# Cross attention that keeps the best 64 keys: no picking instruction, values in four parts, a ring of six turned tiles, another order on ScalarE

## Chip, core and metric

One core of a Trainium2 chip runs the whole program in one launch. The metric is the device time of that launch in microseconds. The program is a decoder of four layers with three sublayers each; the change touches one sublayer, the cross attention of layer 1, which computes its attention in one long stage.

## What is computed

For 4 batches, 16 heads, 512 queries and 1601 keys of width 16: scores, of which each query keeps its 64 largest, a softmax over these, and the product with the values.

```python
def _topk_softmax(scores, k):
    B, H, L, S = scores.shape
    flat = scores.reshape(-1, S)
    vals, idx = jax.lax.top_k(flat, k)
    p = jax.nn.softmax(vals, axis=-1)
    rows = jnp.arange(flat.shape[0])[:, None]
    attn = jnp.zeros_like(flat).at[rows, idx].set(p)
    return attn.reshape(B, H, L, S)
```

Queries, keys and values come from x and the context by two products each (256 to 128 to 256, called low and then k, q or v).

## The kernel before

The stage `best_keys_stage` goes through 256 tiles, one for each batch, head and block of 128 queries, four blocks to a head. Each engine has its own list of instructions, written out by loops over n, and carries it out in order; semaphores tie the engines together. For tile n:

- TensorE (`scores`, line 1061) writes scores of 128x1601 into the PSUM banks 0 to 3. There is one such place, so scores(n) wait until the exponentials of n-1 have been taken from it (`exp_ready`).
- VectorE (`segment`, `rounds`, lines 1226 to 1258) takes the 8 largest of each of 17 segments, and from these candidates in rounds of maximum and replacement the 8 largest of all (`first_round`, then `take_maximum` writes `negmax`) and so on to the 64th. The segments of tile n+1 stand among the rounds k = 5 to 12 of tile n, ahead of `negmax` of n+1. `edge` is a bound from the candidates, from which the exact one is found.
- ScalarE takes the exponentials with `negmax` (line 1194), into a ring of four. `count_below` (line 1166) takes the exponential of `edge` and the signs against it, with a count read from the accumulator (`balance`). `check` (line 1179) takes the signs against the exact bound (`kept_signs`).
- GpSimd multiplies exponentials and signs: `below` (line 989), then `keep` (line 982), which writes `probs`. It also splits keys and queries into three bf16 parts (`divide`, line 969).
- VectorE (`selection`, line 1260) takes the maximum of `below`, picks with `pick_last` by the count which of the 8 is the last kept, and makes the `bound` from it, among the rounds k = 1 to 3.
- TensorE (`turn`, line 1077) turns the probabilities in two halves of 8 and 5 blocks through the same two PSUM banks: each half waits until ScalarE has copied the one before (`copy_turned`, line 1156, waits seen as `turned_copied`). After four tiles `values` (line 1089) multiplies all 13 blocks of four tiles with the values of the head, ScalarE copies the output, TensorE turns it, VectorE normalises it (`keep_output`).

What sets the order are the loops: TensorE's loop n is scores(n), an output's turn, values, turn(n-4) with both halves, and made pieces; ScalarE's loop n is exponentials(n), count_below(n-1), made pieces, the copy of the first half of n-3, check(n-2), the copy of its second half. With LAG = 3, TensorE's loop (line 1111) has:

```python
            for n in range(N + LAG + 3):
                if n < N:
                    scores(n)
...
                if 0 <= n - 1 - LAG < N:
                    turn(n - 1 - LAG)
```

Pieces of keys, queries and values of the batches ("made pieces": `turn_ctx`, `turn_x`, `low_k`, `low_v`, `low_q`, `k`, `q`, `v`) are made ahead of the loop (`beginning`) or one in a tile during it (`during`); for the values of batch 0 it is five in a tile. SyncE stores the split keys and queries to DRAM and loads them, stacked, for two heads at a time.

Of the kernel before, what the change touches and what calls it, by code (L numbers as in the profile page):

```python
# [16 lines left out]
P = 128  # L17
# [775 lines left out]
TOP, BEST_SCALE = 64, 0.25  # L793


def best_keys_stage(core, ctx_in, best, up, down, bq, bk, bv, v, bufs):
# [9 lines left out]
    LAG, EXPS = 3, best.exps.shape[1]  # L806
# [9 lines left out]
    halves = [(0, 8), (8, MT - 8)]  # L816
    CHUNKS = [(c, min(4, MT - c)) for c in range(0, MT, 4)]
    chunk = lambda c: slice(c * BANK, min(M, (c + 1) * BANK))
# [3 lines left out]
    def keys_first(b, fs):  # L822
        out = []
        for c in range(len(CHUNKS)):
            out += [("turn_ctx", b, c, 0), ("turn_ctx", b, c, 1), ("low_k", b, c)] + [("k", b, f, c) for f in fs]
        return out

    def values_after(b):
        out = []
        for c, (t, n) in enumerate(CHUNKS):  # L830
            out += [("low_v", b, c)] + [("v", b, t + i) for i in range(n)]
        return out

    beginning = [("turn_x", 0, 0), ("turn_x", 0, 1), ("low_q", 0), ("q", 0, 0)] + keys_first(0, (0,))
    during = {}

    for c in range(len(CHUNKS)):
        during[c] = [("k", 0, 1, c)]
    for i, name in enumerate(values_after(0)):
        during.setdefault(4 + i // 5, []).append(name)  # L840
    during[TT + LAG + 2] = [("q", 0, 1)]
    for b in range(1, B):
        for i, name in enumerate([("turn_x", b, 0), ("turn_x", b, 1), ("low_q", b), ("q", b, 0), ("q", b, 1)] + keys_first(b, (0, 1)) + values_after(b)):
            during.setdefault(PER * (b - 1) + 12 + i, []).append(name)
    heads_out = {TT * (i + 1) + LAG + 1: i for i in range(B * HB - 1)}
# [3 lines left out]
    order = beginning + [name for n in sorted(during) for name in during[n]]  # L849
# [6 lines left out]
    bank_of = {name: core.bank(i % BANKS if i < FIRST else 7) for i, name in enumerate(order)}  # L856

    last_bank, before_in_bank = None, {}
    for i, name in enumerate(beginning):
        before_in_bank[name] = order[i - BANKS] if i >= BANKS else None  # L860
        if i % BANKS == 7:
            last_bank = name
    for n in range(N + LAG + 3):
        if n - 1 in heads_out:
            before_in_bank["output", heads_out[n - 1]] = last_bank
            last_bank = ("output", heads_out[n - 1])
        for name in during.get(n, []):
            before_in_bank[name] = last_bank
            last_bank = name
    before_in_bank["output", B * HB - 1] = last_bank  # L870

    GROUP = 2
    loads = {}
    for g in range(2, N // (TT * GROUP)):
        loads.setdefault(TT * GROUP * (g - 1), []).append(g)
    stored_before = lambda b, f: [split.at[name] for name in [("k", b, f, c) for c in range(len(CHUNKS))] + [("q", b, f)]]

    with stage(nc, "context_loaded_0", "context_loaded_1", "made_ready", "made_copied", "split_step", "stored_0", "stored_1", "v_stored_0", "v_stored_1",
# [8 lines left out]

        @block.sync
        def _(sp):
            chunks_loaded = [0]  # L890

            def load_chunk():
                i = chunks_loaded[0]
                if i >= len(CHUNKS) * B:
                    return
                b, c = divmod(i, len(CHUNKS))
                t, n = CHUNKS[c]
                if i >= 2:

# [47 lines left out]
            for name in beginning:  # L947
                after(name)
# [3031 lines left out]
```

## Time and profile before

| | us |
|---|---|
| median of three runs | 7056.15 |
| lowest, highest | 7056.01, 7058.81 |
| profiled execution | 7064.62 |
| its span | 7062.9 |

| engine | busy us of the span | share |
|---|---|---|
| TensorE (PE) | 5181.2 | 73% |
| VectorE (DVE) | 4230.3 | 60% |
| ScalarE (ACT) | 3156.3 | 45% |
| GpSimd (POOL) | 2504.8 | 36% |

The profile names tiles without their buffer numbers, and a line is that of the kernel before. Records of one engine that follow each other overlap by about 0.1 us, so the step from one start to the next is shorter than a record. The granted clock of TensorE is given as a share of full speed (0.50 is 1.2 GHz, 1.00 is 2.4 GHz). "Idle before" names what ended an engine's wait.

### The profile page before, as it was taken

The numbers are of one execution on the slowest core, as the hardware profiler recorded it, in microseconds if no ns is written. First come the engines' busy times: TensorE is split into PE (matmuls) and PEld (weight loads), VectorE is DVE, ScalarE is ACT, GpSimd is POOL, SyncE is SP. The second block draws the span as 40 slices with busy tenths as digits, with TensorE's granted clock in tenths as the row PEclk, the third lists the DMA queues.
The fourth block names the chain that finished last, engine by engine and source line by source line (L and its number), as shares of the span: only waits on it lengthen the run. The fifth ranks groups of instructions, "written<-read, shape, count | busy, mean of one in ns | idle before, by whom it ended". The sixth has DMA issues, their size and how long they took to land. (4 is left out here: it accounts for less than half of the span.)

```text
span 7062.9 us, 87813 instructions
## 1 busy us (share of the span) xinstructions
PE 5181.2 (73%) x28910; PEld 2821.8 (40%) x28965; DVE 4230.3 (60%) x14153; ACT 3156.3 (45%) x4529; POOL 2504.8 (35%) x1257
## 2 busy tenths in 40 slices
PE   4898899997485666567566655559955476888887
PEld 2444433332243444444444444436653343333324
DVE  3554444444454788888888888851244356666652
ACT  1522122222153677777777777732201231555551
POOL 1001244545102676677677666630011002000000
PEclk7999999998596666676667666669967787999998
DMA  5200000000421110011010000010011513222200
GB/s 107 38 1 0 32 10 10 1 1 2 75 38 48 31 35 21 10 30 23 22 26 20 26 10 10 10 37 1 0 43 37 88 24 72 56 56 35 41 10 25
DMA packets 160758, 205.06 MB, mean 29 GB/s; under 512 B 42599, under 2 KB 142126, under 8 KB 157486
## 3 DMA queue, kind: packets, MB, share of 16 engines
q1 hardware_dynamic: 133294, 157.97, 10.2%
q10 hardware_dynamic: 27008, 41.47, 3.9%
q8 instruction: 231, 3.78, 0.2%
q14 instruction: 225, 1.84, 0.1%
HBM read 143.04 MB, written 55.49 MB: 28 GB/s over the span
## 5 line engine op out<-in xcount | busy, mean ns | idle before, releaser
L1232 DVE MAX8 l_candidates<-psum 128x8 f32<-128x95 f32 (+1 forms) x4352 | 886.8, 248 | 336.9 <-PE psum L1073 336.4
L987 POOL TENSOR_TENSOR l_probs<-l_exps,l_kept_signs 128x1601 f32<-128x1601 f32 x256 | 800.7, 3128 | 498.2 <-ACT l_kept_signs L1183 497.8
L1086 PE MATMUL psum<-ident,l_probs 128*128 128x128 f32 (+1 forms) x3328 | 704.2, 373 | 307.6 <-ACT l_probsT L1163 288.1
L993 POOL TENSOR_TENSOR l_below<-l_exps,l_signs 128x1601 f32<-128x1601 f32 x256 | 801.2, 3130 | 241.7 <-ACT l_signs L1176 238.0
L1073 PE MATMUL psum<-l_ks,l_qs 96*128 96x512 bf16 (+1 forms) x1024 | 364.3, 505 | 537.8 <-ACT l_exps L1194 520.1
L1086 PEld LDWEIGHTS psum<-ident,l_probs 128*128 128x128 f32 (+1 forms) x3328 | 548.8, 194 | 445.8 <-ACT l_probsT L1163 376.2
L1163 ACT ACTIVATE l_probsT<-psum 128x1024 f32<-128x1024 f32 (+1 forms) x512 | 439.4, 858 | 611.8 <-PE psum L1086 611.8
L3811 ACT ACTIVATE l_ring<-psum 128x512 f32<-128x512 f32 (+1 forms) x832 | 468.2, 596 | 315.3 <-PE psum L3750 314.6
L3890 DVE TENSOR_REDUCE l_maxima<-psum 128x2 f32<-128x800 f32 (+1 forms) x512 | 481.5, 987 | 154.4 <-PE psum L3716 152.8
L1914 POOL TENSOR_TENSOR l_sums<-l_sums,l_ring 128x1024 f32<-128x1024 f32 x192 | 450.9, 2349 | 287.3 <-ACT l_ring L2032 285.8
L1263 DVE MAX8 l_next_best<-l_below 128x8 f32<-128x1601 f32 x256 | 465.9, 1820 | 40.3 <-POOL l_below L993 40.3
L2032 ACT ACTIVATE l_ring<-psum 128x1024 f32<-128x1024 f32 (+1 forms) x208 | 213.0, 1024 | 615.6 <-PE psum L1994 615.6
L1194 ACT ACTIVATE l_exps<-psum,l_negmax 128x1601 f32<-128x1601 f32 x256 | 409.8, 1601 | 42.5 <-DVE l_negmax L1224 42.5
L1073 PEld LDWEIGHTS psum<-l_ks,l_qs 96*128 96x128 bf16 x1024 | 107.9, 125 | 796.7 <-ACT l_exps L1194 558.8
L1176 ACT ACTIVATE l_signs<-l_exps,l_edge_exp 128x1601 bf16<-128x1601 f32 x256 | 418.2, 1634 | 8.5
L1183 ACT ACTIVATE l_kept_signs<-l_exps,l_bound 128x1601 bf16<-128x1601 f32 x256 | 416.1, 1625 | 0.0
L2573 ACT ACTIVATE l_ring<-psum 128x512 f32<-128x512 f32 (+1 forms) x480 | 261.1, 567 | 297.6 <-PE psum L2526 291.0
L2619 DVE TENSOR_REDUCE l_maxima<-psum 128x4 f32<-128x1024 f32 (+4 forms) x260 | 268.0, 1057 | 201.1 <-PE psum L2488 194.7
L2094 DVE TENSOR_REDUCE l_maxima<-psum 128x2 f32<-128x802 f32 (+1 forms) x256 | 244.7, 987 | 227.8 <-PE psum L1960 226.0
L3750 PE MATMUL psum<-l_qs,l_ks 99*128 99x512 bf16 (+1 forms) x832 | 315.6, 405 | 77.9 <-ACT l_ring L3811 34.1
L3716 PE MATMUL psum<-l_ks,l_qs 96*128 96x400 bf16 (+1 forms) x1024 | 284.4, 362 | 50.6 <-DVE l_recip L3894 22.5
L1250 DVE MATCH_REPLACE8 l_candidates<-l_first,l_candidates 128x34 f32<-128x34 f32 (+4 forms) x1536 | 319.2, 208 | 0.3
(586 smaller groups left out, 9567.3 us busy)
## 6 DMA issues: line engine op xcount, KB each, us to landing
l_ks<-l_k_parts SPq DMA_DIRECT2D x192, 100.1 KB, 3.2
l_ks<-l_k_parts SPq DMA_DIRECT2D x96, 200.1 KB, 7.1
l_k_parts<-l_parts SPq DMA_DIRECT2D x144, 128.0 KB
l_ks<-l_k_parts ACTq DMA_DIRECT2D x54, 256.0 KB, 8.5
l_q_parts<-l_parts SPq DMA_DIRECT2D x96, 128.0 KB
l_ctx_rows<-ctx_dram SPq DMA_DIRECT2D x8, 1536.0 KB
l_qs<-l_q_parts ACTq DMA_DIRECT2D x36, 256.0 KB, 16.4
l_v_kept<-l_v SPq DMA_DIRECT2D x4, 1872.0 KB, 6.7
```

The source lines that it names most:

```text
L987: pool.tensor_tensor(best.probs[:], best.exps[:, n % EXPS], bufs.kept_signs[:], ALU.mult).then_inc(probs_ready, 1)
L993: pool.tensor_tensor(best.below[:], best.exps[:, n % EXPS], bufs.signs[:], ALU.mult).then_inc(below_ready, 1)
L1073: last = t_.matmul(core.psum[:, chunk(c)], best.qs[0:ROWS, g % 2, h % GROUP, q * P:(q + 1) * P], best.ks[0:ROWS, g % 2, h % GROUP, chunk(c ...
L1086: last = t_.transpose(core.psum[0:r, 4 * BANK + j * P:4 * BANK + (j + 1) * P], best.probs[:, (kt + j) * P:(kt + j) * P + r], core.ident[:])
L1163: nc.scalar.activation(best.probsT[:, kt:kt + count, q * P:(q + 1) * P], core.psum[:, 4 * BANK:4 * BANK + count * P].rearrange("p (k n) -> ...
L1176: nc.scalar.activation(bufs.signs[:], best.exps[:, n % EXPS], ACT.Sign, scale=-1.0 - 2.0 ** -20, bias=bufs.edge_exp[:, n % 2:n % 2 + 1], a ...
L1183: nc.scalar.activation(bufs.kept_signs[:], best.exps[:, n % EXPS], ACT.Sign, bias=bufs.bound[:, n % 2:n % 2 + 1], accum_out=best.wrong[:, ...
L1232: vec.max(bufs.candidates[:, n % 2, i * BEST:(i + 1) * BEST], core.psum[:, c:c + w]).then_inc(segment_step, 1)
L1263: vec.max(bufs.next_best[:], best.below[:]).then_inc(below_taken, 1)
L1914: pool.tensor_tensor(sums[0:r, g % 2], sums[0:r, g % 2], ring[0:r, e % RING], ALU.add).then_inc(summed, 1)
L3811: nc.scalar.activation(ring[0:r, e % RING], core.bank(4 + e % 2)[0:r], ACT.Exp, scale=SCALE).then_inc(exp_ready, 1)
L3890: last = vec.reduce_max(maxima[:, g % 2, q, h, half], bank[:, :, 0:widths[half]], AX.X)
```

## The change

- `pick_last` is gone. A new instruction, `look_beyond`, writes seven numbers behind the 1601 of `below`: 2.0 for each `wanted` that is greater than the count, else 0, so that the eighth largest of the widened row is the last kept key. It stands in round k = 11, `take_below` and `bound_it` in k = 1 and 2.
- `probsT` is a ring of six turned tiles in place of one place for four, `probs` has two places.
- `values` is done in four parts, parts 0 and 1 in one loop of TensorE, 2 and 3 in the next. The output is turned in bank 6.
- TensorE's loop n turns tile n-3 in place of n-4, and its two halves are apart. ScalarE's loop copies the second half of n-4 right behind the exponentials of n, and the first half of n-3 behind `check`.
- The beginning loads all context rows of batch 0 at once and makes its values too; in the loop one made piece at most stands in a tile, and pieces to be split are at least four tiles apart, GpSimd doing one of the four steps of a split in each tile. Context and low products keep one chunk of 512 in place of a whole row, so half of batch 0's keys are made anew from the context in the loop. Keys and queries are loaded for one head at a time.

The diff, cut to its core:

```diff
-    LAG, EXPS = 3, best.exps.shape[1]
+    EXPS, SLOTS = best.exps.shape[1], best.probsT.shape[1]
+
+    EDGE, BOUND, TURN = 1, 2, 3
+    END = N + TURN + 4
...
+    quarters = [range(0, 4), range(4, 7), range(7, 10), range(10, MT)]
...
+    beginning = [("turn_x", 0, 0), ("turn_x", 0, 1), ("low_q", 0), ("turn_ctx", 0, 0, 0), ("turn_ctx", 0, 0, 1), ("q", 0, 0)]
+    for c in range(len(CHUNKS)):
+        beginning += [("low_k", 0, c)] + [("turn_ctx", 0, c + 1, f) for f in range(DT) if c < LAST] + [("k", 0, 0, c)]
+    for c, (t, n) in enumerate(CHUNKS):
+        beginning += [("low_v", 0, c)] + [("v", 0, t + i) for i in range(n)]
...
+    during = spread(1, 0)
+    for p in range(2, PASSES):
+        during.update(spread(p, max(max(during) + 1, PER * (p - 2) + 10)))
...
+    LAST_TURNED = TT - 1 + TURN + 1
...
         @block.gpsimd
...
+            for n in range(N + BOUND):
+                if 0 <= n - EDGE < N:
+                    below(n - EDGE)
+                if 0 <= n - BOUND < N:
+                    keep(n - BOUND)
+                for part in range(PARTS_STEPS):
+                    if n - part in splits_at:
+                        divide(splits_at[n - part], part)
...
         @block.tensor
...
+            def turn(n, i):
+                if i == 0:
+                    pe.wait_ge(probs_ready, n + 1)
+                kt, count = halves[i]
+                e = len(halves) * n + i
+                if e >= 1:
+
+                    pe.wait_ge(turned_copied, e)
...
+            def values_at(n, part):
+
+                i = heads_at(n, LAST_TURNED + part // 2)
+                if i is not None:
+                    values(i, part)
 
             for name in beginning:
                 make(name)
-            for n in range(N + LAG + 3):
+            for n in range(END):
                 if n < N:
                     scores(n)
-                if n - 1 in heads_out:
-                    turn_output(heads_out[n - 1])
-                if n - 2 - LAG >= 0 and (n - 2 - LAG) % TT == TT - 1:
-                    values((n - 2 - LAG) // TT)
-                if 0 <= n - 1 - LAG < N:
-                    turn(n - 1 - LAG)
-                for name in during.get(n, []):
-                    make(name)
-            turn_output(B * HB - 1)
+                if 0 <= n - TURN < N:
+                    turn(n - TURN, 0)
+                values_at(n, 0)
+                values_at(n, 2)
+                if n in during:
+                    make(during[n])
+                if 0 <= n - TURN < N:
+                    turn(n - TURN, 1)
+                values_at(n, 1)
+                values_at(n, 3)
+                i = heads_at(n, LAST_TURNED + 2)
+                if i is not None:
+                    turn_output(i)
...
         @block.scalar
...
-            for n in range(N + LAG + 1):
+            for n in range(END):
                 if n < N:
                     act.wait_ge(maximum_ready, n + 1)
...
                     nc.scalar.activation(best.exps[:, n % EXPS], core.psum[:, 0:M], ACT.Exp, scale=BEST_SCALE,
                                          bias=best.negmax[:, n % 2:n % 2 + 1]).then_inc(exp_ready, 1)
-                if 1 <= n <= N:
-                    count_below(n - 1)
-                for name in during.get(n, []):
-                    copy_made(name)
-                if 0 <= n - LAG < N:
-                    copy_turned(n - LAG, 0)
-                if 2 <= n <= N + 1:
-                    check(n - 2)
-                if 0 <= n - LAG < N:
-                    copy_turned(n - LAG, 1)
-                if n >= LAG + 1 and (n - LAG) % TT == 0:
-                    i = (n - LAG) // TT - 1
+                if 0 <= n - TURN - 1 < N:
+                    copy_turned(n - TURN - 1, 1)
+                i = heads_at(n, LAST_TURNED + 2)
+                if i is not None:
                     act.wait_ge(values_ready, i + 1)
...
                     nc.scalar.copy(best.output[0:OUT], core.bank(6)[0:OUT, 0:P]).then_inc(output_copied, 1)
+                if 0 <= n - EDGE < N:
+                    count_below(n - EDGE)
+                if 0 <= n - BOUND < N:
+                    check(n - BOUND)
+                if 0 <= n - TURN < N:
+                    copy_turned(n - TURN, 0)
+                if n in during:
+                    copy_made(during[n])
 
         @block.vector
...
+            def look_beyond(n):
+
+                dve.wait_ge(counted, n + 1)
...
+                vec.tensor_scalar(best.below[:, M:M + BEST - 1], bufs.wanted[:], bufs.balance[:, n % 2:n % 2 + 1], 2.0, ALU.is_gt, ALU.mult).then_inc(beyond_ready, 1)
...
-                    if between:
-                        between.pop(0)()
+                    if k == 1 and n >= BOUND:
+                        take_below(n - BOUND)
+                    if k == 2 and n >= BOUND:
+                        bound_it(n - BOUND)
+                    if k == 2 * ROUNDS - 1 and n >= EDGE:
+                        look_beyond(n - EDGE)
...
-                qs=hb("qs", [96, 2, 2, S], BF16), ks=hb("ks", [96, 2, 2, M], BF16), o=o,
-                exps=hb("exps", [P, 4, M]), below=hb("below", [P, M]), probs=hb("probs", [P, M]), probsT=hb("probsT", [P, MT, S]), output=hb("output", [P, P]),
+                qs=hb("qs", [96, 2, S], BF16), ks=hb("ks", [96, 2, M], BF16), o=o,
+                exps=hb("exps", [P, 4, M]), below=hb("below", [P, M + BEST - 1]), probs=hb("probs", [P, 2, M]), probsT=hb("probsT", [P, 6, MT, P]), output=hb("output", [P, P]),
```

## Rows read from the trace of the kernel before

**Rows 1.** Windows: stretch, busy (instructions) of PE, PEld, DVE, ACT, POOL, clock, DMA
```profile
4250.00:4500.00 250.00, 144.80 (x1098) 99.37 (x1098) 214.84 (x1124) 185.55 (x230) 171.89 (x55) 0.62 0.06 14
```

**Rows 2.** One line's instructions: the exponentials; ns least/median/most, first and last start
```profile
L1194 ACT ACTIVATE l_exps<-psum,l_negmax x256: 1592/1596/1620, 2238.3 to 4644.3; 128x1601 f32<-128x1601 f32 x128
```

**Rows 3.** Waits of the stage: who waited for whom, us in total, times, longest
```profile
DVE l_candidates L1232 <- PE psum L1073: 336.4, 80, 49.3
```

**Rows 4.** Timeline of VectorE, first tile: start, us, line, operation, tiles
```profile
2238.15 0.15 DVE L1224 TENSOR_SCALAR l_negmax<-l_first 128x1 f32<-128x1 f32 x1
```

**Rows 5.** Timeline of ScalarE, one ordinary tile
```profile
4122.64 0.69 ACT L1163 ACTIVATE l_probsT<-psum 128x640 f32<-128x640 f32 x1
4123.22 1.60 ACT L1194 ACTIVATE l_exps<-psum,l_negmax 128x1601 f32<-128x1601 f32 x1
4124.70 0.30 ACT L1169 ACTIVATE l_edge_exp<-l_edge,l_negmax 128x1 f32<-128x1 f32 x1
4125.03 1.63 ACT L1176 ACTIVATE l_signs<-l_exps,l_edge_exp 128x1601 bf16<-128x1601 f32 x1
4126.57 0.19 ACT L1176 ACTIVATION_READ_ACCUMULATOR l_signs<-l_exps,l_edge_exp 128x1 f32 x1
4128.18 1.02 ACT L1163 ACTIVATE l_probsT<-psum 128x1024 f32<-128x1024 f32 x1 [1.43 <-PE psum L1086]
4129.10 1.62 ACT L1183 ACTIVATE l_kept_signs<-l_exps,l_bound 128x1601 bf16<-128x1601 f32 x1
```

**Rows 6.** Timeline of TensorE: scores, output's turn, turns, a value burst
```profile
4108.65 1.52 PE L1073 MATMUL psum<-l_ks,l_qs 96*128 96x512 bf16 x4 [3.10 <-ACT l_exps L1194]
4109.98 0.46 PE L1107 MATMUL psum<-ident,l_output 128*128 128x128 f32 x1
...
4126.20 1.95 PE L1086 MATMUL psum<-ident,l_probs 128*128 128x128 f32 x8
4129.26 1.33 PE L1086 MATMUL psum<-ident,l_probs 128*128 128x128 f32 x5 [1.11 <-ACT l_probsT L1163]
...
4134.46 5.24 PE L1100 MATMUL psum<-l_probsT,l_v 128*32 128x128 f32 x104
4139.63 1.09 PE L1086 MATMUL psum<-ident,l_probs 128*128 128x128 f32 x8
```

**Rows 7.** Timeline of VectorE: segments after a head's value burst, negmax, the maximum of `below`, a picking
```profile
4110.28 0.59 DVE L1232 MAX8 l_candidates<-psum 128x8 f32<-128x95 f32 x3 [4.51 <-PE psum L1073]
...
4114.70 0.15 DVE L1224 TENSOR_SCALAR l_negmax<-l_first 128x1 f32<-128x1 f32 x1
...
4123.07 1.82 DVE L1263 MAX8 l_next_best<-l_below 128x8 f32<-128x1601 f32 x1
...
4124.92 0.93 DVE L1270 SCALAR_TENSOR_TENSOR l_picked<-l_wanted,l_balance,l_next_best 128x8 f32<-128x8 f32 x1
```

**Rows 8.** Timeline of ScalarE, first tile: exponentials behind negmax
```profile
2238.34 1.60 ACT L1194 ACTIVATE l_exps<-psum,l_negmax 128x1601 f32<-128x1601 f32 x1 [20.69 <-DVE l_negmax L1224]
```

**Rows 9.** Groups by line in the stage: count, busy us, mean ns, idle before
```profile
L993 POOL TENSOR_TENSOR l_below<-l_exps,l_signs 128x1601 f32<-128x1601 f32 x256 | 801.2, 3130 | 241.7 <-ACT l_signs L1176 238.0 <-POOL l_parts L980 1.3
...
L1270 DVE SCALAR_TENSOR_TENSOR l_picked<-l_wanted,l_balance,l_next_best 128x8 f32<-128x8 f32 x256 | 234.4, 916 | 0.1
```

**Rows 10.** Timeline of GpSimd beside that picking instruction
```profile
4122.81 3.02 POOL L987 TENSOR_TENSOR l_probs<-l_exps,l_kept_signs 128x1601 f32<-128x1601 f32 x1 [0.84 <-ACT l_kept_signs L1183]
```

**Rows 11.** Timeline of TensorE: a low product and the second half of a value piece
```profile
2188.83 3.78 PE L266 MATMUL psum<-xT,l_up_q 128*128 128x512 f32 x4 [0.68 <-ACT xT L1134]
...
2276.50 1.22 PE L266 MATMUL psum<-l_bv,ones 1*128 1x256 f32 x2
```

**Rows 12.** Windows of 1 us within a value burst, columns as in rows 1
```profile
4134.00:4135.00 1.00, 1.00 (x15) 0.51 (x16) 0.97 (x10) 0.83 (x2) 0.21 (x2) 0.50 0.07 16
4139.00:4140.00 1.00, 1.00 (x27) 0.80 (x20) 0.97 (x5) 0.00 (x0) 0.00 (x0) 1.00 0.00 0
```

**Rows 13.** Timeline of TensorE: the turn of the last output
```profile
4682.64 0.33 PE L1107 MATMUL psum<-ident,l_output 128*128 128x128 f32 x1 [0.40 <-ACT l_output L1211]
```

More of the change, by code:

```diff
@@ L828, in values_after @@
[L828 to L845, printed above, removed]
+    PASSES, SPLIT = 1 + B, PARTS_STEPS
+    batch_of = lambda p: max(p - 1, 0)
+    beginning = [("turn_x", 0, 0), ("turn_x", 0, 1), ("low_q", 0), ("turn_ctx", 0, 0, 0), ("turn_ctx", 0, 0, 1), ("q", 0, 0)]
@@ new lines, in best_keys_stage @@
+    before_in_bank, last_in_bank = {}, {}
+    for i, name in enumerate(order):
+        bank = i % BANKS if i < FIRST else 7
+        before_in_bank[name] = last_in_bank.get(bank)
+        last_in_bank[bank] = name
+    splits_at = {n: name for n, name in during.items() if name[0] in "kq"}
+    chunks = [(p, c) for p in range(1, PASSES) for c in range(len(CHUNKS))]
+    heads_at = lambda n, behind: (n - behind) // TT if n >= behind and (n - behind) % TT == 0 and (n - behind) // TT < B * HB else None
@@ L1098, in values @@
+            def values(i, part):
+                b, h = divmod(i, HB)
+                if part == 0:
+                    pe.wait_ge(turned_copied, len(halves) * TT * (i + 1))
+                    if h == 0:
+                        pe.wait_ge(made_copied, at["v", b + 1 if b else 0, MT - 1])
+                    if i >= 1:
+                        pe.wait_ge(out_kept, i)
+                for kt in quarters[part]:
                     r = kt_rows(M, kt)
@@ L1126, in copy_made @@
             def copy_made(name):
-                what, b = name[0:2]
+                what, p = name[0:2]
                 bank = bank_of[name]
@@ L1131, in copy_made @@
                     c, f = name[2:]
-                    last = nc.scalar.copy(bufs.ctxT[:, f, chunk(c)], bank[:, 0:wide(c)])
+                    last = nc.scalar.copy(ctxT_of(p, c)[:, f], bank[:, 0:wide(c)])
                 elif what == "turn_x":
@@ L1136, in copy_made @@
                     c = name[2]
-                    last = nc.scalar.copy(bufs.low[:, chunk(c)], bank[:, 0:wide(c)])
+                    last = nc.scalar.copy(low_of(what[-1], p, c), bank[:, 0:wide(c)])
                 elif what == "low_q":
@@ L1187, in _ @@
                 copy_made(name)
-            for n in range(N + LAG + 1):
+            for n in range(END):
                 if n < N:
@@ L1425 @@
     bound: object
-    last_kept: object
-    picked: object
 def segments_of(keys):
```

395 lines of the change are left out of this document (191 added, 204 removed).

## The prediction

> **What bounds the kernel now.** I read the busy table by stretches first. In a quarter of the changed stage VectorE is busy 86% of the time, ScalarE 74%, GpSimd 69%, TensorE 58% at a mean clock of 0.62 [rows 1]: no engine is full, so the stage goes by an order of waits. The rows of line 1194 give the period: 256 exponentials from 2238.3 to 4644.3 us, 255 intervals, 9.43 us each [rows 2]. The stage is thus 2406 us of the span of 7062.9.
>
> The waits say where those 9.43 us go: VectorE sat 336.4 us for the scores, in 80 waits [rows 3]. The timelines split this. Once per head TensorE runs 5.24 us of value products ahead of a turn [rows 6], which makes the turn late, so the two copies, the next exponentials and the next scores, and VectorE waits 4.5 us [rows 7]. 63 such waits are 284 of the 336 us, and (2406-284)/256 leaves 8.3 us for an ordinary tile, in which VectorE is hardly idle.
>
> Two chains of nearly equal length set these 8.3 us. One is VectorE's own work. The other goes round: exponentials (step to the next instruction 1.48 us, 0.1 us less than their record, as records of one engine overlap by about that) [rows 5], scores 1.52, 0.11 until VectorE begins on them [rows 6, 7], then 4.57 us from the first segment (4110.28) to the end of negmax (4114.85) [rows 7], 0.04 until the exponentials [rows 4, 8]. 1.60+0.04+1.52+0.11+4.57+0.04 = 7.9 us.
>
> **The change, part by part.**
> (a) The picking instruction goes. It takes 916 ns on average, 234 us in all [rows 9]. Its record is long only because it waits: the one that began at 4124.92 ended at 4125.85, just as GpSimd's multiplication of 4122.81 + 3.02 = 4125.83 ended [rows 7, 10]. On VectorE this frees about 0.9 us a tile, but it lies before the segments of the next tile, beside exponentials and scores. With it gone VectorE only arrives earlier at a score bank that the chain of 7.9 us fills. Worth at most 8.3-7.9 = 0.4 us a tile, 100 us.
> (b) The new comparison `look_beyond` (128x7, two immediates or scalars) is put at k = 11, among the segments, that is on the chain. No row shows it. The like 128x1 instruction, negmax, takes 0.15 [rows 7], so 0.12 as a step; the upper bound is the wait that the picking instruction shows, a whole multiplication of GpSimd, 3.13 us [rows 9]. I take 0.12, since in the order worked out below GpSimd is idle at that point.
> (c) The values are cut in four, two parts in each of two tiles. 104 products in the 5.17 us to the next row are 0.050 us each [rows 6]; parts of 32, 24, 24 and 24 products are 1.6 and three times 1.2 us. In before's order this alone would take away most of the 284 us.
> (d) ScalarE's order, and TensorE's with it. This is the step that decides. Before, TensorE's loop n turns tile n-4, and ScalarE copies both halves in its loop n-1, whose exponentials are long done. After, TensorE's loop n turns tile n-3: the first half waits for the copy of the second half of tile n-4, which ScalarE now does in loop n **behind the exponentials of n**; the second half of n-3 waits for the copy of its first half, which ScalarE does in loop n **behind exponentials n, both sign passes and their reads**. And scores(n+1) stand on TensorE's queue behind that second half. TensorE does not pass a waiting turn: it idles 1.1 us between the halves now [rows 6], which is what lies between the end of one group and the start of the next. So scores(n+1) can't start when exponentials n are done, but only after nearly all of ScalarE's loop n, which itself begins only when scores n are reduced. The work of ScalarE and of VectorE on a tile no longer runs side by side but one after the other.
>
> With T the start of exponentials n, from steps of one timeline [rows 5]: exponentials 1.48; second-half copy 0.58 (4122.64 to 4123.22); edge 0.33; signs 1.54 and their read 0.10; kept signs the same 1.64, as their bound was ready at about T+2.4 (maximum over `below` 1.82 [rows 7] and two small ones). That is T+5.67. Copy of the first half, 1.02: T+6.69; TensorE 0.06 later. The first half's turn, 1.95 from T+2.2, is long done. Second half's turn 1.33, less 0.18 by which TensorE's records overlap: T+7.90. Scores 1.52: T+9.42. To VectorE 0.11, its segments and rounds 4.57, the new comparison 0.12, to ScalarE 0.04: **T+14.26**. GpSimd's two multiplications take 6.3 us from T+4.1, end at T+10.5, the split of a piece after them by T+11.7, and `look_beyond` comes at about T+13: no wait there, which is why (b) has its low end.
>
> What else is on that chain: in two of four tiles a part of the values stands between the second turn and the scores, 1.2 us each; in one of four the turn of the output, 0.46 less overlap, 0.3, and the output's copy 0.15 ahead of the edge. 2.85/4 = 0.7 us a tile. The made pieces (143 tiles have one) run between the two turns, where TensorE has 6.75-4.15 = 2.6 us. A low product is 3.78 us at half clock, a value piece twice 1.2 [rows 11]: only the 24 wide low products stick out, by 1.2, and pieces in tiles with a value part, by about 1 us in some 69. Together 100 us at most. Against that, where such a tile keeps TensorE busy for about 6 us, the clock may rise: the granted clock went from 0.50 to 1.00 within the burst of 4133 to 4139 [rows 12], and turn, values and scores behind it would save some 1.6 us in those tiles, also near 100 us. I take 0.05 us a tile for both together and put the rest in the range.
>
> A tile is then 14.26+0.7+0.05 = 15.0 us. The first three tiles have no turn and take 7.9. 252*15.0 + 3*7.9 = 3804 us against 2406: **+1398**.
>
> (e) Ends. The beginning makes the values of batch 0 too (18 pieces) but no longer waits for context in turn; the keys' stores and loads run beside the value pieces. Between -4 and +15 us; I take +3. The tail: before from the last exponentials 4644.3 to the last output's turn at 4682.97, 38.7 us [rows 2, 13]; after, two more turned tiles in the same order of waits and the values in parts, about 31.5: -7. Keys loaded per head instead of per two: 12 issues of SyncE, with 60 us to land in, nothing.
>
> Sum: the profiled execution's 7064.6 +1398 +3 -7 = 8459. The median of the three runs lies 8.5 us under the profiled one, so 8450. All other stages are untouched.
>
> **Rivals.**
> R1, faster: TensorE's turns don't hold the scores, because the copies are in fact a tile ahead. Then (a), (b) and (c) remain: a tile costs 7.9+0.12 = 8.0 us, no wait per head, 255*8.0 = 2040, -366, so about 6690. For it speaks only that VectorE and the value burst are what the waits name now; against it that both waits stand in the code, and that TensorE was idle between halves for just such a wait. It decides if scores(n+1) start within 0.1 us of the exponentials' end. Chance 0.04, its variants included.
> R1b, the same without its gain: the comparison takes part in the shared lock as the picking instruction does. In the order of R1 GpSimd is busy 6.3 of 8.0 us, so a wait of 1.6 us in four tiles of five, 1.3 a tile on the chain: 6690+330 = 7020; with a whole multiplication each time, 7490. The Trainium skill ("VectorE: DVE Perf Modes", What auto-detection actually checks; "SBUF — State Buffer", SBUF: two separate sides) says that a one-source operation whose widths are equal and odd uses both ports and then excludes GpSimd; 7 into 7 would be such a case, and 1 into 1 shows no wait here. Chance 0.02.
> R2, slower but less: the clock is granted in full for second turn, values and scores in every tile. These cost 1.15+0.6+1.52 at half clock and about 0.6+0.35+0.8 at full: -1.5 a tile, about 8070. Against it: TensorE would be busy under half of each period, in bursts of 2 to 4 us, and such bursts ran at 0.50 before. Chance 0.07.
> R3, more: made pieces stick out fully, without a higher clock, and `look_beyond` meets a split of GpSimd now and then: +0.5 a tile, 8580. Chance 0.1, mostly inside the range.
>
> **Numbers.** My forecast 0.77, R3 0.10, R2 0.07, R1 0.04, R1b 0.02. The forecast's own range is 8330 to 8560, from chain steps good to 0.2 us a tile and the clock's share; drawn on towards R2 and R3 it is 8220 to 8600. A measurement here can tell 0.2%, 14 us, from no change. Faster 0.05, same 0.01 (R1b by chance), slower 0.94.
>
> **What would show it.** Exponentials 15 us apart; in an ordinary tile ScalarE idle about 7 us, ahead of the exponentials and waiting for negmax; VectorE idle about 6 us for the scores; scores starting not behind exponentials but right behind five turned blocks, and these right behind the copy of eight; no picking row; `look_beyond` near 0.15. Wrong would be: scores right behind exponentials (R1), a comparison of 1 us or more (R1b), scores of 0.8 us (R2).

## The result, and the profile after

The changed kernel takes 8319.96 us (median of 4 runs, 8292.19 to 8326.98) against 7057.48 before (now four runs; the median of the three in the table above was 7056.15): ratio 1.1776, 95% interval 1.1754 to 1.1799. It is slower by 18%; forecast were 8450 and a range of 8220 to 8600. It lies 10 us under the narrower range that the prediction gives its own forecast, 8330 to 8560. Its profiled execution took 8323.69 us, 1259 more than the one of before.

The row of the exponentials gives the stage again (columns as in [rows 2]). First the changed kernel, with the new comparison `look_beyond` (L1282) and the scores (L1095):

```profile
L1231 ACT ACTIVATE l_exps<-psum,l_negmax x256: 1595/1596/1597, 2247.8 to 5910.0; 128x1601 f32<-128x1601 f32 x128
...
L1282 DVE TENSOR_SCALAR l_below<-l_wanted,l_balance x256: 214/219/2635, 2262.1 to 5920.2; 128x7 f32<-128x7 f32 x128
...
L1095 PE MATMUL psum<-l_ks,l_qs x1024: 192/382/634, 2242.9 to 5904.9; 96*128 96x512 bf16 x171
```

From 2247.8 to 5910.0 are 3662.2 us, 14.36 a tile in 255 intervals, against 2406 and 9.43 [rows 2]: +1256. The first exponentials start 9.5 us later. From the last ones to the turn of the last output (5941.99 + 0.33) are 32.3 us, against 38.7 [rows 2, 13]. 1256+9.5-6.4 = 1259: this is the whole difference.

Windows of the same kernel, columns as in [rows 1], show that every engine is idle for about half of the time or more: VectorE 129 us of 250, where it had 215 [rows 1].

```profile
5000.00:5250.00 250.00, 97.18 (x710) 66.27 (x710) 129.04 (x693) 114.99 (x144) 105.48 (x34) 0.57 0.03 7
```

Its waits within the stage (who waited for whom, us in total, times, longest) hold a closed circle, in which each engine waits for what another delivers: the turn waits for ScalarE's copy, the scores stand behind the turn in TensorE's list, the segments wait for the scores, the exponentials for `negmax`, and the copy stands behind the exponentials in ScalarE's list. [rows 3] had 336.4 us in 80 waits for the scores; now every tile has one. GpSimd's row is on the same rhythm.

```profile
PE psum L1108 <- ACT l_probsT L1197: 2084.5, 438, 7.5
POOL l_below L1011 <- ACT l_signs L1213: 1991.0, 255, 10.5
...
ACT l_exps L1231 <- DVE l_negmax L1261: 1854.9, 256, 9.2
DVE l_candidates L1269 <- PE psum L1095: 1778.0, 256, 62.9
```

The timelines (start, us, instruction, idle before) of one tile with neither values nor a made piece show where the circle is closed. ScalarE, then TensorE, then VectorE, all of the changed kernel:

```profile
5014.04 1.60 ACT L1231 ACTIVATE l_exps<-psum,l_negmax 128x1601 f32<-128x1601 f32 x1 [7.77 <-DVE l_negmax L1261]
5015.53 0.70 ACT L1197 ACTIVATE l_probsT<-psum 128x640 f32<-128x640 f32 x1
5016.11 0.29 ACT L1203 ACTIVATE l_edge_exp<-l_edge,l_negmax 128x1 f32<-128x1 f32 x1
5016.44 1.63 ACT L1213 ACTIVATE l_signs<-l_exps,l_edge_exp 128x1601 bf16<-128x1601 f32 x1
...
5018.07 1.62 ACT L1220 ACTIVATE l_kept_signs<-l_exps,l_bound 128x1601 bf16<-128x1601 f32 x1
...
5019.68 1.00 ACT L1197 ACTIVATE l_probsT<-psum 128x1024 f32<-128x1024 f32 x1
5028.24 1.59 ACT L1231 ACTIVATE l_exps<-psum,l_negmax 128x1601 f32<-128x1601 f32 x1 [7.56 <-DVE l_negmax L1261]
```

```profile
5016.37 1.94 PE L1108 MATMUL psum<-ident,l_probs 128*128 128x128 f32 x8 [7.17 <-ACT l_probsT L1197]
5020.73 1.33 PE L1108 MATMUL psum<-ident,l_probs 128*128 128x128 f32 x5 [2.43 <-ACT l_probsT L1197]
5021.86 1.54 PE L1095 MATMUL psum<-l_ks,l_qs 96*128 96x512 bf16 x4
```

```profile
5023.51 0.59 DVE L1269 MAX8 l_candidates<-psum 128x8 f32<-128x95 f32 x3 [6.30 <-PE psum L1095]
...
5026.73 0.22 DVE L1282 TENSOR_SCALAR l_below<-l_wanted,l_balance 128x7 f32<-128x7 f32 x1
...
5028.05 0.15 DVE L1261 TENSOR_SCALAR l_negmax<-l_first 128x1 f32<-128x1 f32 x1
```

The exponentials had left the score banks at 5015.64. The next scores started at 5021.86, 6.2 us later, right behind the turn of five blocks, which had waited for ScalarE's last copy of that loop (5019.68 + 1.00). Then ScalarE sat 7.56 us until `negmax`. ScalarE's loop (6.6 us) and the way over second turn, scores and VectorE (7.6 us) stand one behind the other: 14.20.

### The profile page after: what moved, and what is told of

Its sections match the earlier page's. It is cut to its first block and busy times, and to the rows that moved or that the text cites. A ratio compares the mean times of both kernels' runs of the same rounds, so it can differ in the third digit from the quotient of the medians.

```text
span 8321.9 us, 88549 instructions
## 1 busy us (share of the span) xinstructions
PE 5238.3 (63%) x29006; PEld 2867.9 (34%) x29007; DVE 4084.9 (49%) x13897; ACT 3166.0 (38%) x4541; POOL 2487.2 (30%) x1256
## 5 line engine op out<-in xcount | busy, mean ns | idle before, releaser
L1108 PE MATMUL psum<-ident,l_probs 128*128 128x128 f32 (+1 forms) x3328 | 771.3, 401 | 2097.5 <-ACT l_probsT L1197 2085.6
L1108 PEld LDWEIGHTS psum<-ident,l_probs 128*128 128x128 f32 (+1 forms) x3328 | 597.9, 209 | 2324.4 <-issue 1928.4
L1231 ACT ACTIVATE l_exps<-psum,l_negmax 128x1601 f32<-128x1601 f32 x256 | 408.6, 1596 | 1854.9 <-DVE l_negmax L1261 1854.9
L1287 DVE MAX8 l_next_best<-l_below 128x8 f32<-128x1608 f32 x256 | 467.4, 1826 | 3.3 <-POOL l_below L1011 3.0
L1123 PE MATMUL psum<-l_probsT,l_v 128*32 128x128 f32 x6656 | 352.7, 373 | 0.8 <-ACT l_probsT L1197 0.8
L1095 PE MATMUL psum<-l_ks,l_qs 96*128 96x512 bf16 (+1 forms) x1024 | 308.4, 439 | 13.7 <-ACT l_exps L1231 13.1
```

Of the source, the lines that this page charges most:

```text
L1108: last = t_.transpose(core.psum[0:r, 4 * BANK + j * P:4 * BANK + (j + 1) * P], best.probs[:, n % 2, (kt + j) * P:(kt + j) * P + r], core.i ...
L1231: nc.scalar.activation(best.exps[:, n % EXPS], core.psum[:, 0:M], ACT.Exp, scale=BEST_SCALE, bias=best.negmax[:, n % 2:n % 2 + 1]).then_in ...
L1287: vec.max(bufs.next_best[:], best.below[:]).then_inc(below_taken, 1)
```

## The experiments

Each is an edit of the changed kernel unless it says otherwise.

### Both copies in ScalarE's own loop, the first ahead of the exponentials

The output's copy moves ahead of the exponentials too.

```diff
             for n in range(END):
-                if n < N:
-                    act.wait_ge(maximum_ready, n + 1)
...
-                if 0 <= n - TURN - 1 < N:
-                    copy_turned(n - TURN - 1, 1)
+                if 0 <= n - TURN < N:
+                    copy_turned(n - TURN, 0)
                 i = heads_at(n, LAST_TURNED + 2)
...
+                if n < N:
+                    act.wait_ge(maximum_ready, n + 1)
...
+                if 0 <= n - TURN < N:
+                    copy_turned(n - TURN, 1)
...
-                if 0 <= n - TURN < N:
-                    copy_turned(n - TURN, 0)
```

> The changed kernel with ScalarE's order alone altered: in its loop n the copy of the first half of tile n-3 and the output's copy stand ahead of the exponentials, the copy of the second half of n-3 right behind them. TensorE's loop, the values in four parts, the ring and the new comparison stay. Theory (the scores wait for copies that stand behind the exponentials): a tile falls from 14.4 us to the chain exponentials, scores, segments, 8.0 us, or 8.8 if the comparison now meets GpSimd's multiplication and waits for its end, as one of its 256 records did in the changed kernel (2.63 us); 6700 to 6950 us in all. Rival (value parts and made pieces ahead of the scores on TensorE, at half clock, cost the time): they all stay, so over 8000 us.

8227.63 us, ratio 1.165 (1.1631 to 1.167). The named circle is open and only 92 us are won. By the number alone this is what my rival said (over 8000 us, the value parts and made pieces on TensorE being the cost); the rows say otherwise. ScalarE, then GpSimd, then TensorE of this kernel:

```profile
4910.96 1.59 ACT L1239 ACTIVATE l_exps<-psum,l_negmax 128x1601 f32<-128x1601 f32 x1
...
4914.94 0.19 ACT L1213 ACTIVATION_READ_ACCUMULATOR l_signs<-l_exps,l_edge_exp 128x1 f32 x1
...
4923.68 1.02 ACT L1197 ACTIVATE l_probsT<-psum 128x1024 f32<-128x1024 f32 x1 [6.94 <-PE psum L1108]
4924.60 1.59 ACT L1239 ACTIVATE l_exps<-psum,l_negmax 128x1601 f32<-128x1601 f32 x1
```

```profile
4915.20 3.24 POOL L1011 TENSOR_TENSOR l_below<-l_exps,l_signs 128x1601 f32<-128x1601 f32 x1 [7.22 <-ACT l_signs L1213]
4918.40 3.22 POOL L1018 TENSOR_TENSOR l_probs<-l_exps,l_kept_signs 128x1601 f32<-128x1601 f32 x1
```

```profile
4912.60 1.52 PE L1095 MATMUL psum<-l_ks,l_qs 96*128 96x512 bf16 x4 [0.16 <-ACT l_exps L1239]
4921.67 1.97 PE L1108 MATMUL psum<-ident,l_probs 128*128 128x128 f32 x8 [7.55 <-POOL l_probs L1018]
```

Scores now stand right behind the exponentials, as expected. But a second circle closes: exponentials, signs (4915.1), `below`, `keep` (4921.62), turn (the copy starts at 4923.68), copy, and the next exponentials, which the copy now precedes: 13.64 us. TensorE is idle 7.55 us ahead of the turn, for `probs`, so its value parts and pieces are not what fills the tile. The turn of n-3 needs `probs` of n-3, which GpSimd finishes in its loop n-1, behind `below` of n-2. My expectation had followed TensorE and ScalarE and left GpSimd out. What both orders share is that a turn is waited for in the loop right after the one in which its input is made.

### Turning one loop later

```diff
-    END = N + TURN + 4
+    END = N + TURN + 5
...
-    LAST_TURNED = TT - 1 + TURN + 1
+    LAST_TURNED = TT - 1 + TURN + 2
...
-                if 0 <= n - TURN < N:
-                    turn(n - TURN, 0)
+                if 0 <= n - TURN - 1 < N:
+                    turn(n - TURN - 1, 0)
...
-                if 0 <= n - TURN < N:
-                    turn(n - TURN, 1)
+                if 0 <= n - TURN - 1 < N:
+                    turn(n - TURN - 1, 1)
```

> The changed kernel with TensorE's part alone altered: its loop n turns tile n-4 (both halves) and the values, the output and their keeping come a loop later; ScalarE's list stays as changed. Theory: the turns of loop n then need only copies of ScalarE's loop n-1, whose exponentials are done, so the scores start right behind the exponentials again: 8.0 to 8.8 us a tile, 6700 to 6950 us. Rival (value parts and pieces on TensorE, or ScalarE's new list itself): still over 8000 us.

7089.09 us, ratio 1.0048 (1.0034 to 1.0062). Of the 1262 us between the two medians (8319.96 and 7057.48), one loop's offset on one engine takes back 1231. Its exponentials run from 2243.6 to 4675.1, 9.54 us a tile. TensorE of one such tile:

```profile
4123.91 1.33 PE L1108 MATMUL psum<-ident,l_probs 128*128 128x128 f32 x5 [2.49 <-ACT l_probsT L1197]
4125.17 1.51 PE L1123 MATMUL psum<-l_probsT,l_v 128*32 128x128 f32 x24
4127.41 1.52 PE L1095 MATMUL psum<-l_ks,l_qs 96*128 96x512 bf16 x4 [0.73 <-ACT l_exps L1231]
```

The turn still waits for a copy, but for one of ScalarE's loop n-1, and scores wait for the exponentials alone. Value parts, pieces and ScalarE's list are as in the changed kernel, so the rival falls: step (d) of the prediction is shown. The total is still above my 6700 to 6950. What keeps this kernel at 9.5 is visible in it too. One tile in four takes 11.9 us (the other three 8.6 to 9.0, as means from the starts of L1231): there the output's turn waits for its copy, which stands behind the exponentials, ahead of the scores. And the comparison now costs 1544 ns on average, up to a whole multiplication: the record below ends at 4107.37, GpSimd's at 4107.34. TensorE, then VectorE, then GpSimd:

```profile
4136.91 0.48 PE L1130 MATMUL psum<-ident,l_output 128*128 128x128 f32 x1 [3.11 <-ACT l_output L1240]
4137.18 1.54 PE L1095 MATMUL psum<-l_ks,l_qs 96*128 96x512 bf16 x4
```

```profile
4104.08 3.29 DVE L1282 TENSOR_SCALAR l_below<-l_wanted,l_balance 128x7 f32<-128x7 f32 x1
```

```profile
4104.13 3.21 POOL L1018 TENSOR_TENSOR l_probs<-l_exps,l_kept_signs 128x1601 f32<-128x1601 f32 x1
```

### More work on TensorE: the first half turned twice

```diff
-                for j in range(count):
+                for j in [*range(count)] * (2 if i == 0 else 1):
```

> The changed kernel with the eight blocks of each first half turned twice, the same data into the same place, 1.95 us more of TensorE work in each tile at half clock. It ends 0.6 us before the copy it is followed by (6.1 of 6.7 us after the exponentials' start). Theory (clock: tiles with a made piece took 14.23 us against 14.70 of those without, since the longer burst brings the granted clock to 1.00 for second turn, value part and scores): 255 tiles at some 13.5 in place of 14.4 us, about 8100 us. Rival (TensorE's time on the chain only grows with its work): in the two of four tiles with value parts up to 1.5 us more, 8320 to 8500 us.

8296.43 us, ratio 1.1754 (1.1734 to 1.1774): 24 us less than the changed kernel's median, not 220. The two intervals overlap (1.1754 to 1.1799 for the changed kernel), so a gain in the total isn't shown; what it shows is that turning 256 times eight blocks once more cost nothing. TensorE of a tile like the one above:

```profile
5022.57 3.65 PE L1108 MATMUL psum<-ident,l_probs 128*128 128x128 f32 x16 [7.18 <-ACT l_probsT L1197]
5027.34 1.33 PE L1108 MATMUL psum<-ident,l_probs 128*128 128x128 f32 x5 [1.11 <-ACT l_probsT L1197]
```

The mean score product fell from 439 to 368 ns, and the mean granted clock of the profiled execution rose from 0.761 to 0.798. Sorted by whether TensorE has a made piece between two exponentials (tiles 6 to 254), tiles without one fell from 14.70 to 14.17 us, and those with one rose from 14.23 to 14.50. The rise comes from the 66 of these that also have a value part (14.65 to 15.38), where the doubled turn, the part and the piece are more than TensorE's wait between the halves holds; the other 71 fell from 13.85 to 13.68. So tiles with room gain and much of it is given back: 112 x 0.53 = 59 us against 137 x 0.27 = 37.

### The kernel before without the picking instruction

To `before`, `look_beyond` was added in round k = 11 and `pick_last` taken out, with nothing else moved but the `bound`, which is made one round earlier.

```diff
+            def look_beyond(n):
+                dve.wait_ge(counted, n + 1)
...
+                vec.tensor_scalar(best.below[:, M:M + BEST - 1], bufs.wanted[:], bufs.balance[:, n % 2:n % 2 + 1], 2.0, ALU.is_gt, ALU.mult).then_inc(beyond_ready, 1)
...
-                def pick_last():
...
+                    if k == 2 * ROUNDS - 1 and n >= 1:
+                        look_beyond(n - 1)
```

> The kernel before with one part of the change alone: the picking instruction replaced by the comparison in round 11. Theory (VectorE's freed 0.9 us lie beside the chain of exponentials and scores): at most 0.4 us a tile or 100 us less, 6950 to 7060 us; and as GpSimd multiplies at round 11 here (from 4126.83 to 4130.08 in the timeline, round 11 at 4129.8), the comparison waits some 0.3 to 0.5 us on the chain, which may eat it all. Rival (VectorE's busy time sets the tile): 0.8 us a tile less, 6850 us.

7097.11 us, ratio 1.0048 (1.0031 to 1.0064). This part alone makes the kernel slower by 38 us, outside the 6950 to 7060 that I expected. The comparison takes 609 ns on average where [rows 9] had 916 for picking, but picking stood where VectorE was early, and this one stands ahead of `negmax`. By line, columns as in [rows 9]:

```profile
L1270 DVE TENSOR_SCALAR l_below<-l_wanted,l_balance 128x7 f32<-128x7 f32 x256 | 155.9, 609 | 2.9 <-ACT l_signs L1178 2.9
```

### The output's copy ahead of the exponentials

To "turning one loop later", the output's copy was moved on ScalarE:

```diff
             for n in range(END):
-                if n < N:
-                    act.wait_ge(maximum_ready, n + 1)
...
-                if 0 <= n - TURN - 1 < N:
-                    copy_turned(n - TURN - 1, 1)
                 i = heads_at(n, LAST_TURNED + 2)
...
                     nc.scalar.copy(best.output[0:OUT], core.bank(6)[0:OUT, 0:P]).then_inc(output_copied, 1)
+                if n < N:
+                    act.wait_ge(maximum_ready, n + 1)
...
+                if 0 <= n - TURN - 1 < N:
+                    copy_turned(n - TURN - 1, 1)
```

> TensorE's turns a loop later as before in these runs, and on ScalarE the output's copy moved from behind the exponentials and the second-half copy to ahead of them. Theory: of the 9.5 us a tile of the run with later turns, one tile in four took 11.9 us where the others took 8.6 to 9.0, because the output's turn on TensorE waited for that copy ahead of the scores, and the late scores then brought the comparison to the start of a multiplication of GpSimd (3.29 us). With the copy ahead that tile falls to 8.6 to 8.8: 63 times 3.2 us, 7089 - 200 = 6890 us. Rival (that tile is long by its value parts): they lie in other tiles and stay, so no change, 7080 us.

6920.83 us, ratio 0.9787 (0.977 to 0.9803): 168 us less than 7089.09, or 2.6% of `before` by the two ratios, which were measured on different chips. The class of 11.9 us is gone, all four are at 8.7 to 9.0. The comparison's mean is 1075 ns.

### The comparison's numbers read from PSUM

To that, the seven constants are copied once into an unused corner of PSUM and read from there:

```diff
+                wanted = core.psum[:, 3 * BANK + 256:3 * BANK + 256 + BEST - 1]
                 if n == 0:
                     dve.wait_ge(wanted_ready, BEST - 1)
+                    step(vec.tensor_copy(wanted, bufs.wanted[:]))
...
-                vec.tensor_scalar(best.below[:, M:M + BEST - 1], bufs.wanted[:], bufs.balance[:, n % 2:n % 2 + 1], 2.0, ALU.is_gt, ALU.mult).then_inc(beyond_ready, 1)
+                vec.tensor_scalar(best.below[:, M:M + BEST - 1], wanted, bufs.balance[:, n % 2:n % 2 + 1], 2.0, ALU.is_gt, ALU.mult).then_inc(beyond_ready, 1)
```

> The same, and the seven numbers that the comparison reads lie in PSUM (columns of the fourth score bank that no scores use) instead of SBUF. Theory (the comparison from SBUF to SBUF waits until GpSimd's multiplication ends, 1.5 us on average in the run with later turns, 0.8 to 0.9 in its ordinary tile, and stands on the chain): it falls to about 0.2 us, the tile from 8.55 to the chain of 7.9 to 8.1 us, 255 tiles to about 2070 us: 6700 to 6750 us, faster than the kernel before by some 5%. Rival (the comparison is long for another reason, or what binds is ScalarE or TensorE at 8.5 us): no change against the run beside it, 6890 us.

6743.36 us, ratio 0.9547 (0.9531 to 0.9563), another 177 us less and faster than both kernels. The comparison by instruction (ns least/median/most) and a window:

```profile
L1284 DVE TENSOR_SCALAR l_below<-psum,l_balance x256: 205/213/225, 2261.6 to 4338.6; 128x7 f32<-128x7 f32 x128
```

```profile
4000.00:4250.00 250.00, 157.65 (x1372) 106.05 (x1372) 236.83 (x1280) 210.48 (x261) 197.86 (x64) 0.69 0.06 14
```

None of 256 comparisons waits now. VectorE is busy 95% of the window where it was 86% [rows 1], and a tile takes 8.16 us.

### The values in one piece

To the last kernel, all four parts in one loop of TensorE, behind the second turn:

```diff
-                i = heads_at(n, LAST_TURNED + part // 2)
+                i = heads_at(n, LAST_TURNED)
...
-                values_at(n, 0)
-                values_at(n, 2)
...
-                values_at(n, 1)
-                values_at(n, 3)
+                for part in range(4):
+                    values_at(n, part)
```

> The last kernel with the four value parts in one place, all behind the second turn of one loop, 104 products between that turn and the next scores. It prices the cut of the values in the order that doesn't wait. Theory: TensorE's work in that one tile is 1.5+1.95+1.3+5.2 us at half clock, some 2 us over the 8 us of the tile, less if the clock rises: 63 times 1 to 3 us, 60 to 190 us more than the kernel with parts. Rival (the parts cost as much as they save, since two tiles in four carry 1.6 and 1.2 us more): the same time within 30 us.

6944.66 us, ratio 0.9819 (0.9801 to 0.9837): 201 us more than with parts, a little over the 60 to 190 expected. TensorE of one head's end:

```profile
4026.83 4.53 PE L1123 MATMUL psum<-l_probsT,l_v 128*32 128x128 f32 x104
4031.30 0.86 PE L1095 MATMUL psum<-l_ks,l_qs 96*128 96x512 bf16 x4
```

The burst stands in the way of the scores, 3.1 us a head (201/64). In this order, which doesn't wait for the copies, doing the values in parts is worth far more than leaving out the picking instruction (last experiment).

### ScalarE's second sign pass done twice

```diff
-                nc.scalar.activation(bufs.kept_signs[:], best.exps[:, n % EXPS], ACT.Sign, bias=bufs.bound[:, n % 2:n % 2 + 1],
-                                     accum_out=best.wrong[:, n:n + 1]).then_inc(checked, 1)
+                for taken in (first_pass, checked):
+                    nc.scalar.activation(bufs.kept_signs[:], best.exps[:, n % EXPS], ACT.Sign, bias=bufs.bound[:, n % 2:n % 2 + 1],
+                                         accum_out=best.wrong[:, n:n + 1]).then_inc(taken, 1)
+                    act.wait_ge(taken, n + 1)
```

> The changed kernel (its own order) with the sign pass of `check` done twice on ScalarE, the same values into the same place, with a wait between: 1.62 us and about 0.1 more a tile, the engine being idle 7 to 8 us a tile there. Theory (all of ScalarE's loop stands on the chain between two scores): the full price, 256 times 1.7, +435 us, less where the longer idle time or a clock change shifts TensorE, 8650 to 8780 us. Rival (ScalarE's idle time hides it): 8320 us.

8863.8 us, ratio 1.2549 (1.2528 to 1.257): 544 us more than the changed kernel, 2.1 a tile. ScalarE:

```profile
5015.45 1.62 ACT L1221 ACTIVATE l_kept_signs<-l_exps,l_bound 128x1601 bf16<-128x1601 f32 x1
...
5017.19 1.63 ACT L1221 ACTIVATE l_kept_signs<-l_exps,l_bound 128x1601 bf16<-128x1601 f32 x1
...
5018.94 1.02 ACT L1197 ACTIVATE l_probsT<-psum 128x1024 f32<-128x1024 f32 x1
```

From the first pass to the copy are 3.49 us where the changed kernel has 1.61 (5018.07 to 5019.68): +1.88, with its waits, fully on the chain, though ScalarE is busy 46% of the time (114.99 of 250 above). The rest, some 0.25 us a tile, is more than expected (8650 to 8780 us); the mean score product is 493 ns where it was 439, which fits a lower clock in a longer tile, and 4 x 54 ns are 0.2 us.

### The kernel before, without picking and without the wait

The two edits above together, on `before`: no picking instruction, constants in PSUM. Against the kernel before without the picking instruction:

```diff
+                wanted = core.psum[:, 3 * BANK + 256:3 * BANK + 256 + BEST - 1]
...
+                    step(vec.tensor_copy(wanted, bufs.wanted[:]))
...
-                vec.tensor_scalar(best.below[:, M:M + BEST - 1], bufs.wanted[:], bufs.balance[:, n % 2:n % 2 + 1], 2.0, ALU.is_gt, ALU.mult).then_inc(beyond_ready, 1)
+                vec.tensor_scalar(best.below[:, M:M + BEST - 1], wanted, bufs.balance[:, n % 2:n % 2 + 1], 2.0, ALU.is_gt, ALU.mult).then_inc(beyond_ready, 1)
```

> The kernel before with the picking instruction replaced by the comparison in round 11, as in the run of that kind, but with the seven numbers read from PSUM, so that the comparison doesn't wait for GpSimd. It prices the picking instruction alone. Theory (the 0.9 us of the picking instruction lie beside the chain of exponentials, scores and segments, which keeps its 7.9 us and now has 0.12 more): within 40 us of the kernel before, 7020 to 7065 us. Rival (VectorE's own work bounds the tile, and the earlier loss of 38 us came from the lock only): 0.8 us a tile less, some 6860 us.

7045.74 us (median of 10) against 7061.02 (of 13), ratio 0.998 (0.997 to 0.9989). By line:

```profile
L1272 DVE TENSOR_SCALAR l_below<-psum,l_balance 128x7 f32<-128x7 f32 x256 | 56.0, 219 | 2.4 <-ACT l_signs L1178 2.4
```

Picking took 234 us of VectorE [rows 9], and putting a comparison that doesn't wait in its place is worth 15 us (8 to 21 by the interval). That is the net of both: the comparison does stand on the chain, with a step of about 0.13 us. By an estimate, 15 + 256 x 0.13, the picking instruction alone was worth some 48 us.

## Why the prediction was right, point by point

**(a) Picking, at most 100 us:** right as a bound. The last experiment gives 15 us net of the comparison that takes its place, some 48 without it by the estimate there. The instruction stood before the segments, in time that VectorE would have waited anyway.

**(b) The comparison at 0.12 us a step:** right here, for the reason given. Its record has a median of 219 ns and a step of 0.13 (5012.52 to the next start at 5012.65 in another tile). GpSimd is idle at that point. One of the 256 did meet a multiplication: it began at 5914.60 and took 2.63 us, to 5917.23, as `below` ended at 5914.19 + 3.02 = 5917.21. R1b had the mechanism right, but its condition, a GpSimd that multiplies when the comparison comes, isn't met in the changed kernel, that one tile aside. It is met in four others (means of 1544, 1157, 1075 and 609 ns), one of them with a tile of 13.6 us (both copies in ScalarE's own loop), so the order decides and not the tile's length; a PSUM source ends it. R1b's price for the wait was 330 us, and ending it gave 177. That waits end with GpSimd's instruction is what the Trainium skill says of the pair of ports the two engines share ("SBUF — State Buffer", SBUF: two separate sides), and that a PSUM operand keeps an instruction out of the mode that needs both ports is in "VectorE: DVE Perf Modes" (Why PSUM operands drop a tier). The traces agree with both: 1075 ns and a longest of over 3 us with the source in SBUF, 225 ns at most with it in PSUM.

**(c) The values in parts:** 201 us where nothing else stands in the way, against "most of the 284" as forecast. The 284 were somewhat too much: by the starts of L1194 in the kernel before, the tile with a head's burst takes 12.15 us and the others 8.44 on average, 3.7 us a head or 234 in 63. In the changed kernel itself they are on the chain anyway.

**(d) The order of waits:** right, and it is the change. Forecast for a tile without extras T+14.26, measured 14.20 in the tile shown and 14.23 as the mean of the 27 tiles with neither values, output nor a made piece; ScalarE's last copy ends at T+6.64 (forecast 6.69), the scores start at T+7.82 (7.90), the next exponentials at T+14.20 (14.26). Undoing that one offset gives back 1231 of 1262 us, and 1.88 us put into ScalarE's half idle loop come out as 2.1 us a tile. R1's condition, scores within 0.1 us of the exponentials, was not met in the changed kernel. It was met in the tile shown with both copies in ScalarE's own loop (4912.60 against 4912.55), without R1's gain, as another circle had closed there; and with it where the turn was moved: R1's 6690 is 46 us under the profiled 6735.69 of the kernel that has both the offset and the PSUM source.

**The term that was mis-sized** is the clock, which I had netted against the made pieces at 0.05 us a tile. The stage was forecast at +1398 and is +1256, 142 us less. By the starts of the exponentials, tiles 6 to 254: 112 tiles without a made piece take 14.70 us where 14.26+0.7 = 14.96 was forecast, and 137 with one take 14.23. The mean is 14.44 against 15.01, which over 252 tiles is 143 us. About 65 of these (252 x 0.26) lie in tiles with values: without a piece they take 15.0 us, where 14.26+1.2 = 15.46 was forecast, and their four score products 1.2 us in sum in place of 1.5. The other 78 are the pieces: they were to cost 0.05 on the mean of all tiles, 13 us, and instead make each of 137 tiles shorter by 0.47, 64 us. Windows of 1 us (columns as in [rows 1]) show how the clock rises, in a tile with values between and behind its turns and no made piece; the TensorE rows are of the same tile:

```profile
5034.00:5035.00 1.00, 0.44 (x9) 0.06 (x1) 0.00 (x0) 0.89 (x1) 1.00 (x1) 0.50 0.00 0
5036.00:5037.00 1.00, 1.00 (x27) 0.60 (x25) 0.00 (x0) 0.00 (x0) 1.00 (x1) 0.92 0.00 0
5037.00:5038.00 1.00, 0.85 (x8) 0.30 (x4) 0.04 (x1) 0.00 (x0) 1.00 (x1) 1.00 0.00 0
```

```profile
5032.44 1.94 PE L1123 MATMUL psum<-l_probsT,l_v 128*32 128x128 f32 x32
...
5036.20 0.86 PE L1123 MATMUL psum<-l_probsT,l_v 128*32 128x128 f32 x24
5036.99 0.86 PE L1095 MATMUL psum<-l_ks,l_qs 96*128 96x512 bf16 x4
```

With more products between the halves the granted clock goes from 0.50 to 1.00 just as TensorE comes to the part of its work that is on the chain, so scores take 0.86 us and not 1.54. A made piece does the same in a part of the tiles: of those with neither values nor output, the 27 without a piece have four score products of 1.54 us in sum, the 36 with one 1.21, and take 13.69 us in place of 14.23. I had this effect (1.6 us in such tiles) and let the pieces' own length cancel it, while most of that length fits into TensorE's wait between its halves. That the clock is the cause, and not the pieces' place, is what the doubled first half shows: tiles without a piece fell by 0.53 us with nothing but repeated turns. The same term is what R3 had the wrong way round: pieces were to stick out and lengthen the tiles. The split into 65 and 78 us is worked out from means of classes and wasn't tested by itself. R2 supposed the full clock in every tile; it was so in a part.

**(e) The ends:** the beginning was forecast at +3 (between -4 and +15) and is +9.5. The granted clock is 1.00 from 2205 to 2208 and 0.50 from 2210 on, with TensorE busy without a break between 2208 and 2212, and the value products' steps go from 0.63 to 1.15 us; the first scores wait for the last of them. TensorE of the changed kernel:

```profile
2208.20 0.70 PE L266 MATMUL psum<-l_down_v,l_exps 128*128 128x256 f32 x2
...
2222.74 1.22 PE L266 MATMUL psum<-l_down_v,l_exps 128*128 128x256 f32 x2
...
2242.94 1.49 PE L1095 MATMUL psum<-l_ks,l_qs 96*128 96x512 bf16 x4 [0.55 <-ACT l_v L1187]
```

I had taken the value pieces as cover for the keys' way through DRAM; at half clock they are longer than what they cover. The tail was forecast at -7 and is -6.4.

## What to carry to other kernels

Before an offset between two loops is shortened, write out the circle through every engine's queue, the one that looks idle too: if an instruction waits for something that another engine does behind the thing this engine delivers next, the two engines' loops add up, and nothing in the busy shares tells it. In a kernel bound by waits, an instruction's worth is its place: picking took 234 us of VectorE, and with the comparison in its stead the kernel before became 15 us faster where the comparison didn't wait and 38 us slower where it did, ahead of `negmax`. Where a tiny VectorE instruction is seen to last until GpSimd's ends, a constant operand held in PSUM can take the wait away.

## What the hardware showed unexpectedly

Added work made tiles shorter: turning eight blocks twice took 0.53 us off the tiles without a made piece, as the granted clock was higher when scores came (368 against 439 ns a product, over all tiles). A comparison of 7 numbers waited for GpSimd's instructions while `negmax`, of 1 number, never did. Both by instruction (ns least/median/most), in the kernel with the output's copy ahead:

```profile
L1282 DVE TENSOR_SCALAR l_below<-l_wanted,l_balance x256: 218/976/3087, 2272.6 to 4523.8; 128x7 f32<-128x7 f32 x128
```

```profile
L1261 DVE TENSOR_SCALAR l_negmax<-l_first x256: 152/154/155, 2258.1 to 4512.9; 128x1 f32<-128x1 f32 x128
```

Moving the comparison's source to PSUM brought its mean from 1075 to 213 ns and the kernel from 6920.83 to 6743.36 us.
